# A decoder layer on eight cores: the order of work between the cross attention and the experts is changed

## The chip, the cores and the metric

The kernel runs on all 8 NeuronCores of one Trainium2 chip. Each core takes 4 of the 32 batch elements and all the weights, and the cores exchange nothing. The metric is the device time of the slowest core in microseconds (us), the median over runs.

A core has TensorE (PE in the profile, its weight loads PEld), VectorE (DVE), ScalarE (ACT), GpSimd (POOL) and SyncE (SP), which here only issues DMAs. Each engine carries out its own instructions in order, and they wait for each other through semaphores.

## What is computed

For each element (256 rows of 256 numbers), with `_layernorm` after every step:

```python
x = _layernorm(x + attn(x, Wq, Wf, Wi, g_weight, Wo))         # gated linear attention, 8 heads
x = _layernorm(x + xattn(x, ctx, w_kv, w_q, w_out1, w_out2))  # 16 heads of 64, softmax, then
                                                              # relu(out @ w_out1) @ w_out2, normalised
x = _layernorm(x + ffn(x, ...))

# ffn: a mixture of experts over all rows, E = 8, H = 512, K = 2
probs = softmax(xf @ gate_w + gate_b)
gates, expert_idx = top_k(probs, K)
h = relu(einsum('nc,ech->neh', xf, w1) + b1)
expert_out = einsum('neh,ehc->nec', h, w2) + b2
out = sum over the K chosen experts of gate * expert_out
```

## The kernel before, in words

The kernel is one program with three passes, whose engines' instruction streams are written out one behind the other: the linear attention over four elements, the cross attention over four elements, the experts over all 1024 rows of the core. Products with `hi` and `lo` parts (lines 61 to 63) compute one float32 product in three passes; a matrix has a rounded part `hi` (made by ScalarE) and a rest `lo = raw - hi` (made by VectorE).

**Cross attention.** Sixteen heads are taken as 8 pairs. For a pair, TensorE makes scores (L1179), VectorE their maxima (L1438), ScalarE the exponentials into the buffer E (L1365), VectorE the reciprocals of the sums, GpSimd divides (L1100, four instructions: two heads j by two tiles tt of 128 rows), TensorE transposes (L1202, unit `t{p},{tt}`), ScalarE and VectorE copy the two halves into PT, and TensorE weighs the values (L1214, unit `o{p}`). After the last pair come the head projection (unit `h`, 48 products), the output projection (`z`, L68), and on VectorE `centre`, `add_residual` and `normalise`, with a power on GpSimd (L1114) ahead of each of the last two.

**Routing.** The rows of element n are routed while element n + 1 is computed: transposed (`g`, L1246), multiplied by the gate (`l`, L1257), chosen on VectorE (`route_logits`, `route_choice`), counted (`r`, L1268), and given slots in a list of blocks of 128 rows, each of one expert. GpSimd then sends the rows to their slots in the tensor dispatched_rows by four indirect DMAs (`dispatch`, L1088). After three elements the first 5 blocks (`EARLY`) are full in any case, and VectorE fixes their order (`order_early`, which writes `o_block_rows`). The last element has no successor: it is routed inside the experts' pass, between the first blocks' work.

**Experts.** 23 blocks are taken in turn. GpSimd gathers a block (`gather`, L1888), TensorE transposes it (`fetch`, e_xps), ScalarE and VectorE split it (e_xbT), TensorE multiplies by w1 with the bias rows (`hidden`, e_hps), ScalarE rectifies, TensorE transposes (`hidden_transposed`, e_tps), multiplies by w2 (`results`, e_yps), and GpSimd scatters the result (`scatter`, L2002). The rounded parts of w1 are made per expert by `round_piece` on ScalarE and `rest_piece` on VectorE, in the last element of the cross attention. The biases go through DRAM as three bfloat16 parts (`store_biases`, `load_biases`) into the first three partitions of two tensors of rows, which GpSimd clears first (`clear_biases`).

All orders are written by hand; no planner moves anything.

## Time and profile before

| | |
|---|---|
| median of 3 runs | 497.41 us (497.14 to 514.68) |
| the profiled execution | 495.79 us |
| its slowest core, first to last instruction | 494.0 us |
| the other cores | 486.7 to 493.2 us |
| TensorE busy on the slowest core | 412.5 us (83%) |
| VectorE, ScalarE, GpSimd busy | 325.9, 205.7, 164.2 us |
| mean granted TensorE clock | 0.937 of full speed |

The profile shows one execution on its slowest core; times are us from the start of the span. The linear attention takes it to about 128, the four elements of the cross attention to about 355, the blocks to 469, and the sums and the last normalisation the rest. A busy share of TensorE counts modelled ends of pipelined instructions. The granted clock is 1.00 at full speed (2.4 GHz) and 0.50 at half (1.2 GHz).

### The profile page before, as it was taken

The numbers are of one execution on the slowest core, as the hardware profiler recorded it, in microseconds if no ns is written. First come the engines' busy times: TensorE is split into PE (matmuls) and PEld (weight loads), VectorE is DVE, ScalarE is ACT, GpSimd is POOL, SyncE is SP. The second block draws the span as 40 slices with busy tenths as digits, with TensorE's granted clock in tenths as the row PEclk, the third lists the DMA queues.
The fourth block names the chain that finished last, engine by engine and source line by source line (L and its number), as shares of the span: only waits on it lengthen the run. The fifth ranks groups of instructions, "written<-read, shape, count | busy, mean of one in ns | idle before, by whom it ended". The sixth has DMA issues, their size and how long they took to land.

```text
span 494.0 us, 8166 instructions; the slowest of 8 cores (486.7 to 494.0 us)
## 1 busy us (share of the span) xinstructions
PE 412.5 (83%) x2670; PEld 328.6 (67%) x2678; DVE 325.9 (66%) x840; ACT 205.7 (42%) x545; POOL 164.2 (33%) x276
## 2 busy tenths in 40 slices
PE   4398989878698999999999899984768799999800
PEld 3266667646686789766987688753656588788700
DVE  0959897965576755888388947888758255433344
ACT  4323335424268932875258624876121122222003
POOL 5300202010305511446034531545714545444312
PEclk9789999988699999999999999998879999999965
DMA  6871263424120001100110010698101212321062
GB/s 181 219 194 31 76 171 78 126 75 128 35 66 2 0 2 46 44 24 24 43 44 2 1 45 2 179 310 279 55 26 44 78 58 77 121 67 49 12 170 85
DMA packets 36484, 40.35 MB, mean 82 GB/s; under 512 B 4978, under 2 KB 31862, under 8 KB 36441
## 3 DMA queue, kind: packets, MB, share of 16 engines
q1 hardware_dynamic: 33468, 32.46, 23.3%
q0 software_dynamic: 2976, 7.38, 4.7%
q8 instruction: 23, 0.38, 0.3%
q14 instruction: 17, 0.14, 0.1%
HBM read 25.60 MB, written 11.47 MB: 75 GB/s over the span
## 4 chain that ended last, share of the span: by engine, by line
PE 47%; DVE 17%; issue 5%; DMA 4%; ACT 3%; POOL 3%; another core or an unknown queue 0%; SPq 0%; POOLq 0%; DVEq 0%; ACTq 0%
PE c_ring L61 6%; PE e_yps L68 6%; PE c_ring L62 5%; PE c_ring L63 5%; PE c_score L1179 4%; PE c_ring L1214 3%; PE c_ring L1202 3%; DVE c_top L1438 2%; PE e_hps L61 2%; PE e_tps L2074 2%; PE e_hps L63 2%; PE e_hps L62 2%; ACT c_E L1365 2%; PE g_grp L462 1%; POOL e_xb L1888 1%
## 5 line engine op out<-in xcount | busy, mean ns | idle before, releaser
L1100 POOL TENSOR_SCALAR c_E<-c_E,c_recip 128x256 f32<-128x256 f32 x128 | 59.3, 482 | 77.0 <-DVE c_recip L1444 77.0
L1365 ACT ACTIVATE c_E<-c_score,c_bias 128x256 f32<-128x256 f32 x128 | 59.0, 482 | 0.0
L68 PE MATMUL e_yps<-e_w,e_hT 128*128 x184 | 43.5, 379 | 0.0
L1202 PE MATMUL c_ring<-s_ident,c_E 128*128 128x128 f32 x256 | 35.9, 280 | 7.6 <-POOL c_E L1100 6.0
L1438 DVE TENSOR_REDUCE c_top<-c_score 128x4 f32<-128x1024 f32 x32 | 39.1, 1221 | 3.3 <-PE c_score L1179 3.1
L1202 PEld LDWEIGHTS c_ring<-s_ident,c_E 128*128 128x128 f32 x256 | 27.9, 142 | 16.9 <-POOL c_E L1100 11.7
L2002 POOL DMA_INDIRECT expert_shares<-e_y_sb,e_xb x23 | 24.6, 1068 | 40.2 <-DVE e_y_sb L2191 37.5
L1214 PE MATMUL c_ring<-c_PT,c_V 128*64 128x256 f32 x256 | 34.3, 393 | 4.2 <-issue 3.5
L68 PEld LDWEIGHTS e_yps<-e_w,e_hT 128*128 128x128 f32 x184 | 33.2, 190 | 3.9
L462 PE MATMUL g_grp<-g_level_x,g_level_k 128*128 128x256 f32 x128 | 31.3, 396 | 2.9 <-issue 2.9
L462 PEld LDWEIGHTS g_grp<-g_level_x,g_level_k 128*128 128x128 f32 x128 | 25.3, 199 | 9.5 <-issue 6.0
L2184 DVE COPY e_hT<-e_tps 128x512 f32<-128x512 f32 x23 | 15.9, 690 | 23.0 <-PE e_tps L2074 20.7
L1888 POOL DMA_INDIRECT e_xb<-dispatched_rows,o_block_rows x23 | 25.5, 1111 | 11.6 <-issue 6.8
L2135 ACT ACTIVATE e_xbT_hi<-e_xps 128x256 fp32r<-128x256 f32 x23 | 8.8, 384 | 48.0 <-PE e_xps L2044 36.1
L2141 ACT ACTIVATE e_h_f<-e_hps 128x512 f32<-128x512 f32 x23 | 13.8, 598 | 35.4 <-PE e_hps L63 30.7
L1365 ACT ACTIVATION_READ_ACCUMULATOR c_E<-c_score,c_bias 128x1 f32 x128 | 27.6, 215 | 0.0
L363 POOL TENSOR_TENSOR g_rms<-g_msq,s_neg_half 128x2 f32<-128x2 f32 x4 | 2.8, 698 | 74.0 <-DVE g_msq L748 74.0
L1357 ACT ACTIVATE c_PT<-c_ring 128x512 f32<-128x512 f32 x32 | 19.3, 603 | 16.5 <-PE c_ring L1202 16.5
L2191 DVE COPY e_y_sb<-e_yps 128x256 f32<-128x256 f32 x23 | 9.7, 424 | 24.6 <-PE e_yps L68 21.7
L1214 PEld LDWEIGHTS c_ring<-c_PT,c_V 128*64 128x64 f32 x256 | 16.0, 136 | 13.5 <-issue 5.2
L1433 DVE COPY c_PT<-c_ring 128x512 f32<-128x512 f32 x32 | 21.9, 684 | 4.0 <-PE c_ring L1202 3.3
L61 PE MATMUL e_hps<-e_w_hi,e_xbT_hi 128*128 x46 | 22.5, 489 | 2.1 <-DMA e_b_rows<-bias_rows 2.1
(265 smaller groups left out, 1156.5 us busy)
## 6 DMA issues: line engine op xcount, KB each, us to landing
e_w_raw<-in_L_ffn_w_dram SPq DMA_DIRECT2D x8, 512.0 KB, 10.6
e_w<-in_L_ffn_w_dram SPq DMA_DIRECT2D x8, 512.0 KB
dispatched_rows<-s_unfilled SPq DMA_DIRECT2D x1, 3036.0 KB, 16.2
c_wkv_raw<-in_L_xattn_w_kv_dram SPq DMA_DIRECT2D x4, 512.0 KB, 5.4
e_share<-expert_shares SPq DMA_DIRECT2D x8, 256.0 KB, 5.9
g_level_x<-g_level_q SPq DMA_DIRECT2D x16, 96.0 KB, 2.3
g_x_in<-in_x_dram SPq DMA_DIRECT2D x4, 256.0 KB, 7.2
g_base_x<-g_base_f SPq DMA_DIRECT2D x16, 64.0 KB, 2.1
```

The lines of the kernel that those rows point to most:

```text
L61: nc.tensor.matmul(out, w_at(w.hi), m_at(m.hi), start=first, stop=False, skip_group_check=True)
L62: nc.tensor.matmul(out, w_at(w.hi), m_at(m.lo), start=False, stop=False, skip_group_check=True)
L63: return nc.tensor.matmul(out, w_at(w.lo), m_at(m.hi), start=False, stop=last, skip_group_check=True)
L68: return nc.tensor.matmul(out, w, m, start=first, stop=last, skip_group_check=True)
L462: mm = nc.tensor.matmul(to[:, 256 * m:256 * m + 256], level_k[:, lev, c * T + b * P:c * T + b * P + P], level_x[:, lev, c, :, b * 64:b * 6 ...
L1100: ins = nc.gpsimd.tensor_scalar(e, e, recip[:, p % 4, j, tt:tt + 1], 1.0, ALU.mult, ALU.mult)
L1202: mm = nc.tensor.transpose(to[:, m * P:m * P + P], E[:, p % 4, j, tt, st * P:st * P + P], ident[:])
L1214: mm = nc.tensor.matmul(to[heads, 0:T], V[:, st, p, j, :], PT[:, p % 2, 2 * j + st, :], start=st == 0, stop=st == TT - 1, tile_position=(0 ...
L1365: ins = nc.scalar.activation(E[:, p % 4, j, tt, :], score[:, 2 * (p % 2) + j, tt, :], ACT.Exp, bias=bias[:, p % 4, j, tt:tt + 1], scale=SCALE,
L1438: dve.tensor_reduce(top[:, p % 4], score[:, 2 * (p % 2):2 * (p % 2) + 2], AX.X, ALU.max).then_inc(top_made, 1)
L1888: self.nc.gpsimd.indirect_dma_start(self.xb[:, position % self.XB, :], None, self.shared.dispatched, bass.IndirectOffsetOnAxis(self.router ...
L2002: nc.gpsimd.indirect_dma_start(shares, bass.IndirectOffsetOnAxis(xb[:, b % XB, D:D + 1].bitcast(I32), 0), y_sb[:, b % YB, :], None, bounds ...
```

## The change

Seven things are moved; no arithmetic is added or left out.

1. GpSimd divides both heads of a tile before the next tile and signals each tile; TensorE waits per tile.
2. In the last element VectorE's `order_early` and the rests of w1 change places with the copies of the last two heads: two rests stand between them, the block order behind them.
3. The rests of experts 6 and 7 are made by GpSimd, ahead of its first gathers.
4. The bias rows have a place of their own; they are cleared before the cross attention and loaded in element 0.
5. Of the 5 early gathers two stay ahead of the two powers, one goes between them, two behind.
6. In the experts' pass the first two hidden products and the transposes of the first stand ahead of the last element's `g`; one scatter goes behind the gathers of blocks 5 to 7; ScalarE and VectorE follow this order.
7. SyncE loads w1 ahead of the store of element 2 and the residual of element 3, and w2 behind them.

```diff
@@ SyncE, cross attention
             for i in range(B - 2):
                 inputs(i + 2, i)
+                if i == 0:
+                    experts.load_biases(sp)
                 store(i)
                 residual(i + 1)
+            sp.wait_ge(unit_ready, number(B - 1, "v3") + 1)
+            experts.load(sp, 0, 1)
             store(B - 2)
             residual(B - 1)
-            sp.wait_ge(unit_ready, number(B - 1, "v3") + 1)
-            sp.wait_ge(router.bias_stored, 16 * 2 * router.PARTS)
-            experts.load(sp)
-            sp.wait_ge(*heads_done)
-            experts.load_biases(sp)
+            experts.load(sp, 1, 2)
             store(B - 1)
@@ GpSimd, cross attention
             router.build(pool, shared.filled_all)
+            experts.clear_biases()
...
-                    for j in range(2):
-                        for tt in range(TT):
+                    for tt in range(TT):
+                        for j in range(2):
...
-                    ins.then_inc(normal, 1)
+                        ins.then_inc(normal, 1)
...
                 if i == B - 1:
+                    for e in range(experts.POOL_FROM, experts.NE):
+                        experts.pool_rest_piece(pool, e)
                     pool.wait_ge(router.sent, 16 * TOP * TT * i)
                     pool.wait_ge(router.ordered, 1)
-                    for b in range(router.EARLY):
+                    for b in range(2):
                         experts.gather(b)
-                    pool.wait_ge(*heads_done)
-                    experts.clear_biases()
                 for n in range(2):
                     pool.wait_ge(var_made, i * 2 + n + 2)
                     nc.gpsimd.tensor_tensor(rstd[:, n], var[:, n], neg_half[:], ALU.pow).then_inc(rstd_made, 1)
+                    if i == B - 1:
+                        for b in [2] if n == 0 else range(3, router.EARLY):
+                            experts.gather(b)
@@ TensorE, probabilities_transposed
-                pe.wait_ge(normal, n * PAIRS + p + 2)
                 for tt in range(TT):
+                    pe.wait_ge(normal, (n * PAIRS + p) * TT + tt + 2)
@@ VectorE, step of the last element
-                        elif p == 6:
-                            order_early(n - 1)
...
+                    if last and unit == f"o{PAIRS - 2}":
+                        for e in range(2):
+                            experts.rest_piece(ve, e)
                     if last and unit == f"o{PAIRS - 1}":
-                        for e in range(0, 7):
+                        order_early(n - 1)
+                        for e in range(2, experts.POOL_FROM - 1):
                             experts.rest_piece(ve, e)
@@ ExpertWeights
+    POOL_FROM = 6
...
-        self.b1_rows = over_heads.tensor("b1_rows", [P, NE, HID], BF16)
-        self.b2_rows = over_heads.tensor("b2_rows", [P, NE, D], BF16)
+        self.b1_rows = raw.tensor("b1_rows", [P, NE, HID], BF16)
+        self.b2_rows = raw.tensor("b2_rows", [P, NE, D], BF16)
...
+    def pool_rest_piece(self, pool, e):
+        pool.wait_ge(self.w_hi, e + 1)
+        self.rest_of(self.nc.gpsimd, e).then_inc(self.w1_lo_pool, 1)
@@ experts_pass: GpSimd, TensorE, ScalarE, VectorE
             scatter(0)
-            scatter(1)
             pool.wait_ge(router.sent, 16 * TOP * TT)
             for b in range(EARLY, XB):
                 gather(b)
+            scatter(1)
             scatter(2)
...
             hidden(0, expert[0])
+            hidden_transposed(0)
+            hidden(1, expert[1])
             last_element["pe_g"]()
-            hidden_transposed(0)
+            fetch(2)
             last_element["pe_l"]()
-            fetch(2)
-            hidden(1, expert[1])
             last_element["pe_r"]()
...
             rectify(0)
+            rectify(1)
             last_element["act_g"]()
+            copy_rows(2)
             last_element["act_exponentials"]()
-            copy_rows(2)
-            rectify(1)
...
-            weights.rest_piece(ve, 7)
+            weights.rest_piece(ve, weights.POOL_FROM - 1)
...
             last_element["logits"]()
+            rows_rest(2)
             last_element["choice"]()
-            rows_rest(2)
```

On VectorE, at the last heads of the last element, stood before (c_PT is a copy for weighing, c_oT_lo the rest of a head pair, o_waiting begins and o_block_rows ends the block order, e_w_lo is a rest of w1, c_stats begins `centre`):

```order
L1433 COPY c_PT<-c_ring 128x4x128 [waits c_unit_ready]
L1430 TENSOR_TENSOR c_oT_lo<-c_ring,c_oT_hi 128x256 [waits c_act_read]
L1623 TENSOR_TENSOR o_waiting<-r_count,o_ends 128x64
...
L1611 SCALAR_TENSOR_TENSOR o_block_rows<-o_block_f,o_row 128x5
L1631 SCALAR_TENSOR_TENSOR o_waiting<-o_order,o_waiting 128x64
L1433 COPY c_PT<-c_ring 128x4x128 [waits c_unit_ready,r_chain]
L1430 TENSOR_TENSOR c_oT_lo<-c_ring,c_oT_hi 128x256 [waits c_act_read] x2
L1903 TENSOR_TENSOR e_w_lo<-e_w_raw,e_w_hi 128x1024 [waits e_w_hi] x7
L1586 TENSOR_TENSOR r_is_high<-r_place,r_high 128x16
...
L1449 BN_STATS c_stats<-c_ring 128x6 [waits c_unit_ready,r_chain]
```

and stands now:

```order
L1437 COPY c_PT<-c_ring 128x4x128 [waits c_unit_ready]
L1434 TENSOR_TENSOR c_oT_lo<-c_ring,c_oT_hi 128x256 [waits c_act_read]
L1912 TENSOR_TENSOR e_w_lo<-e_w_raw,e_w_hi 128x1024 [waits e_w_hi] x2
L1434 TENSOR_TENSOR c_oT_lo<-c_ring,c_oT_hi 128x256 [waits c_act_read]
L1627 TENSOR_TENSOR o_waiting<-r_count,o_ends 128x64
...
L1615 SCALAR_TENSOR_TENSOR o_block_rows<-o_block_f,o_row 128x5
L1635 SCALAR_TENSOR_TENSOR o_waiting<-o_order,o_waiting 128x64
L1912 TENSOR_TENSOR e_w_lo<-e_w_raw,e_w_hi 128x1024 [waits e_w_hi,r_chain]
L1912 TENSOR_TENSOR e_w_lo<-e_w_raw,e_w_hi 128x1024 [waits e_w_hi] x2
L1590 TENSOR_TENSOR r_is_high<-r_place,r_high 128x16
...
L1453 BN_STATS c_stats<-c_ring 128x6 [waits c_unit_ready,r_chain]
```

The block order has gone from ahead of the last c_PT to behind the last head pair, and of seven rests two now stand ahead of that pair and three behind the block order.

On GpSimd, from the last dispatch DMA of element 2 to the first gathers behind the last element's dispatch, stood before (c_rstd is a power, expert_shares a scatter):

```order
L1088 DMA dispatched_rows<-r_rows,r_slot_103 2944x264
L1888 DMA e_xb<-dispatched_rows,o_block_rows 128x264 [waits r_ordered,r_sent]
L1888 DMA e_xb<-dispatched_rows,o_block_rows 128x264 x4
L1877 MEMSET e_b_rows 128x2048 [waits c_unit_ready]
L1877 MEMSET e_b_rows 128x1024
L1114 TENSOR_TENSOR c_rstd<-c_var,s_neg_half 128x2 [waits c_var_made] x2
...
L1088 DMA dispatched_rows<-r_rows,r_slot_103 2944x264
L2002 DMA expert_shares<-e_y_sb,e_xb 2048x256 [waits e_y_made] x2
L1888 DMA e_xb<-dispatched_rows,o_block_rows 128x264 [waits r_ordered,r_sent]
L1888 DMA e_xb<-dispatched_rows,o_block_rows 128x264 [waits r_ordered] x2
L2002 DMA expert_shares<-e_y_sb,e_xb 2048x256 [waits e_y_made]
```

and stands now:

```order
L1089 DMA dispatched_rows<-r_rows,r_slot_103 2944x264
L1912 TENSOR_TENSOR e_w_lo<-e_w_raw,e_w_hi 128x1024 [waits e_w_hi] x2
L1897 DMA e_xb<-dispatched_rows,o_block_rows 128x264 [waits r_ordered,r_sent]
L1897 DMA e_xb<-dispatched_rows,o_block_rows 128x264
L1115 TENSOR_TENSOR c_rstd<-c_var,s_neg_half 128x2 [waits c_var_made]
L1897 DMA e_xb<-dispatched_rows,o_block_rows 128x264
L1115 TENSOR_TENSOR c_rstd<-c_var,s_neg_half 128x2 [waits c_var_made]
L1897 DMA e_xb<-dispatched_rows,o_block_rows 128x264 x2
...
L1089 DMA dispatched_rows<-r_rows,r_slot_103 2944x264
L2019 DMA expert_shares<-e_y_sb,e_xb 2048x256 [waits e_y_made]
L1897 DMA e_xb<-dispatched_rows,o_block_rows 128x264 [waits r_ordered,r_sent]
L1897 DMA e_xb<-dispatched_rows,o_block_rows 128x264 [waits r_ordered] x2
L2019 DMA expert_shares<-e_y_sb,e_xb 2048x256 [waits e_y_made] x2
```

Two rests have come ahead of the gathers, the two memsets have gone, the powers stand among the gathers, and the second scatter stands behind three of them.

On TensorE, at the start of the experts, stood before (an e_hps<-e_w_hi,e_xbT_lo row is the last of a hidden product, e_tps the transposes of hidden rows; e_route<-s_ident,r_rows is `g`, e_route<-r_gate_w is `l`, e_route<-r_mask is `r`):

```order
L63 MATMUL e_hps<-e_w_hi,e_xbT_lo 128x512
L1246 MATMUL e_route<-s_ident,r_rows 128x128 [waits c_dve_read,r_x2_made]
L1246 MATMUL e_route<-s_ident,r_rows 128x128 x3
L2074 MATMUL e_tps<-s_ident,e_h_f 128x128 [waits e_h_made]
L2074 MATMUL e_tps<-s_ident,e_h_f 128x128 x3
L1257 MATMUL e_route<-r_gate_w,c_yg 128x8 [waits c_dve_read,c_act_read]
L1257 MATMUL e_route<-r_gate_w,c_yg 128x8 x3
L2098 TENSOR_LOAD r_expert_of
...
L63 MATMUL e_hps<-e_w_hi,e_xbT_lo 128x512
L1268 MATMUL e_route<-r_mask,r_earlier_token 128x24 [waits c_act_read,r_mask_made]
```

and stands now:

```order
L63 MATMUL e_hps<-e_w_hi,e_xbT_lo 128x512
L2092 MATMUL e_tps<-s_ident,e_h_f 128x128 [waits e_h_made]
L2092 MATMUL e_tps<-s_ident,e_h_f 128x128 x3
L2080 ISA [waits e_x_lo]
...
L63 MATMUL e_hps<-e_w_hi,e_xbT_lo 128x512
L1250 MATMUL e_route<-s_ident,r_rows 128x128 [waits c_dve_read,r_x2_made]
L1250 MATMUL e_route<-s_ident,r_rows 128x128 x3
L2116 TENSOR_LOAD r_expert_of
...
L2061 MATMUL e_xps<-s_ident,e_xb 128x128
L1261 MATMUL e_route<-r_gate_w,c_yg 128x8 [waits c_dve_read,c_act_read]
L1261 MATMUL e_route<-r_gate_w,c_yg 128x8 x3
L1272 MATMUL e_route<-r_mask,r_earlier_token 128x24 [waits c_act_read,r_mask_made]
```

The row transposes `g` have gone from behind the first hidden product to behind the second.

## Rows read from the trace of the kernel before

**Rows 1.** The page's head line: the slowest core's span.

```profile
span 494.0 us, 8166 instructions; the slowest of 8 cores (486.7 to 494.0 us)
```

**Rows 2.** Table of stretches: bounds, length, busy per engine, TensorE clock, DMA share, GB/s.

```profile
205.00:259.00 54.00, 52.03 (x423) 42.29 (x419) 39.80 (x106) 29.81 (x95) 20.81 (x40) 1.00 0.09 31
313.00:368.00 55.00, 39.89 (x285) 30.95 (x285) 42.59 (x118) 28.66 (x79) 28.52 (x43) 0.88 0.60 181
343.00:344.00 1.00, 0.43 (x3) 0.00 (x0) 0.12 (x1) 0.54 (x2) 0.00 (x0) 0.50 1.01 366
349.00:350.00 1.00, 1.00 (x8) 1.00 (x8) 1.00 (x2) 0.00 (x0) 1.00 (x1) 0.71 0.46 131
```

**Rows 3.** The chain of waits through the seam: start, length, what.

```profile
341.67 4.94 DMA dispatched_rows<-r_rows,r_slot
...
355.74 2.72 POOL e_b_rows L1877 x2
...
358.90 2.28 DMA e_b_rows<-bias_rows
...
361.66 0.90 PE e_hps L61
```

**Rows 4.** TensorE in order of time: start, length, instruction, idle before.

```profile
342.07 1.36 PE L1214 MATMUL c_ring<-c_PT,c_V 128*64 128x256 f32 x8 [3.50 <-issue]
344.36 0.58 PE L61 MATMUL c_ring<-c_oT_hi,c_w_hi 128*128 128x256 f32 x1 [0.93 <-DVE c_oT_lo L1430]
...
364.49 1.05 PE L1246 MATMUL e_route<-s_ident,r_rows 128*128 128x128 f32 x4
...
367.58 0.38 PE L2062 MATMUL e_hps<-e_b_rows,r_ones 128*128 x1
```

**Rows 5.** The chain of waits in element 0 and in element 1.

```profile
162.91 1.86 POOL c_E L1100 x4
164.82 1.09 PE c_ring L1202 x8
...
215.18 1.24 DVE c_top L1438
```

**Rows 6.** VectorE in order of time, seven places.

```profile
330.88 0.42 DVE L1555 TENSOR_TENSOR r_new<-r_have 128x64 f32<-128x64 f32 x1
...
337.58 0.21 DVE L1623 TENSOR_TENSOR o_waiting<-r_count,o_ends 128x64 f32<-128x64 f32 x1
...
341.27 0.69 DVE L1433 COPY c_PT<-c_ring 128x512 f32<-128x512 f32 x1
...
344.22 8.03 DVE L1903 TENSOR_TENSOR e_w_lo<-e_w_raw,e_w_hi 128x1024 fp32r<-128x1024 f32 x7
...
355.42 0.76 DVE L1449 BATCH_NORM_STATS2 c_stats<-c_ring 128x6 f32<-128x256 f32 x2 [2.23 <-PE c_ring L68]
...
367.51 0.17 DVE L1521 TENSOR_TENSOR r_logit<-e_route,r_gate_b 128x16 f32<-128x16 f32 x1 [0.28 <-PE e_route L1257]
...
371.51 0.22 DVE L1555 TENSOR_TENSOR r_new<-r_have 128x64 f32<-128x64 f32 x1
```

**Rows 7.** GpSimd's groups, forms apart: line, operation, count, busy, mean ns, idle before.

```profile
L359 POOL TENSOR_SCALAR g_k<-g_a 128x512 f32<-128x512 f32 x4 | 2.6, 650 | 7.8 <-ACT g_a L537 7.8
```

**Rows 8.** GpSimd in order of time, five places.

```profile
149.71 1.86 POOL L1100 TENSOR_SCALAR c_E<-c_E,c_recip 128x256 f32<-128x256 f32 x4 [16.04 <-DVE c_recip L1444]
...
347.43 1.22 POOL L1888 DMA_INDIRECT e_xb<-dispatched_rows,o_block_rows  x1 [4.78 <-DMA dispatched_rows<-r_rows,r_slot]
...
351.17 1.96 POOL L1888 DMA_INDIRECT e_xb<-dispatched_rows,o_block_rows  x1 [0.30 <-issue]
...
380.33 0.97 POOL L1088 DMA_INDIRECT dispatched_rows<-r_rows,r_slot  x1 [0.30 <-issue]
...
384.15 1.05 POOL L1888 DMA_INDIRECT e_xb<-dispatched_rows,o_block_rows  x1 [0.30 <-issue]
```

**Rows 9.** The page's DMA issues, gathers: count, median us from issue to landing.

```profile
e_xb<-dispatched_rows,o_block_rows POOLq DMA_INDIRECT x23, 2.8
```

More of the change, by code:

```diff
@@ L1891, in gather, with load @@
                                           oob_is_err=False).then_inc(self.xb_loaded[position % self.XB], 16)
-    def load(self, sp):
-        for n, (src, to) in enumerate(self.pieces):
+    def load(self, sp, first, last):
+        for n in range(first * self.NE, last * self.NE):
+            src, to = self.pieces[n]
             sp.dma_start(to, src).then_inc(self.loaded[n // self.together], 16)
@@ L2059, in hidden @@
                     pe.wait_ge(bias_loaded, 32)
-                    pe.wait_ge(weights.w1_lo, NE)
+                    pe.wait_ge(weights.w1_lo, weights.POOL_FROM)
+                    pe.wait_ge(weights.w1_lo_pool, NE - weights.POOL_FROM)
                 to = hps[:, b % 2, :]
```

5 lines of the change are left out of this document (4 added, 1 removed).

## The prediction, made before the run

> **What bounds the kernel now.** I read the page's head first, then the table of stretches, then the chain of waits, and last the engines' own timelines around the place that is changed. The profiled execution took 495.79 us, its slowest core 494.0 us of that [rows 1]; the median of the three runs shown is 497.41, so my sums are made against 495.79 and 1.62 us are added at the end. The table shows two kinds of stretch [rows 2]: in an element of the cross attention (205 to 259) TensorE is busy 52.03 of 54 us, but in the last element and the seam to the experts (313 to 368) only 39.89 of 55 us. Nearly all that the change touches lies in that seam.
>
> Through the seam the chain runs like this [rows 3]: the last dispatch of element 2 is issued at 341.67 and lands 4.94 us later, five gathers follow, then two memsets of 2.72 us on GpSimd, then the load of the bias rows for 2.28 us, and at 361.66 the first hidden product of the experts. After it the chain passes through the transposes of the last element's rows (364.49) [rows 4], the routing on VectorE (logits at 367.51) [rows 6] and the dispatch, to the first gather that needed that dispatch (384.15) [rows 8]. TensorE takes the blocks in order and stands before this gather (block 5), so the rest of the kernel is that gather plus a constant. **What the change is worth is how far it moves the gather of block 5**, and how far it shortens the elements before.
>
> **Half-pair order of the division.** GpSimd now finishes both heads of one token tile before the other tile, and TensorE may transpose the first tile while the second is divided. That can give at most the second half of TensorE's eight transposes per wait, half of 1.09 us less the overlap, 0.45 us, and only where GpSimd is on the chain. That is twice in element 0 (one of the two is at 162.91, followed by TensorE at 164.82) [rows 5]. In elements 1 and 2 VectorE carries the chain through that stretch (it takes over at 215.18) [rows 5]. I take 2 x 0.45 = 0.9 us gained; none is the lower bound, and 2.6 us the upper, if one wait more in each later element and two in the last were on the path.
>
> **The seam, step by step.** Before, VectorE computes the block order (3.7 us, from 337.58 to the copy at 341.27) between the last two heads' copies, and TensorE stands still for 3.50 us before the last head pair at 342.07 [rows 4, 6]. Now the head copies go first. The copy for weighing takes the block order's place at 337.58, the last head pair follows the one before it at about 338.6, and ScalarE has its copy at 340.3. But two weight rests, 8.03/7 = 1.15 us each [rows 6], now stand ahead of VectorE's rest of that pair; they can start at 339.8, so this rest comes at 342.1 to 342.5 and the head projection starts at 342.5, not 344.36 [rows 4]: 1.9 us earlier. At the old pace of the projection its result would be at 353.5, where VectorE's statistics started at 355.42 [rows 6].
>
> VectorE then has the block order 3.7, three rests 3.4 and the weights of element 2, 1.0 us (from the end of the seven rests at 352.25 to the idle time of 2.23 us before 355.42 [rows 6]): free at 350.6 if nobody slows it. Here the two rests moved to GpSimd matter. They start when the dispatch is issued, at about 343.6, in the middle of the block order. **Their own length** is in no row. One input of 512 columns takes 650 ns [rows 7], one of 256 columns 1.86/4 = 0.465 us [rows 5]: 1024 columns of one input would be 1.0 (by the slope) to 1.3 us (twice the 650 ns), which is the lower bound, and reading two tensors twice that, 2.0 to 2.6. I take 2.3 us each. The Trainium skill (GPSIMD Engine Reference, section Elementwise — side-by-side cycle accounting) has 4497 ns for a two-input operation on 2048 columns; halved, an estimate of 2.25 us, and the sum would be the same. **What they cost VectorE:** while GpSimd divided, VectorE's r_new at 330.88 took 0.42 us, against 0.22 at 371.51 with GpSimd idle [rows 6]: it lost 0.20 us, less than the 0.465 us of one division. I read this as waiting for the other engine's operation to end, so a 2.3 us operation stops VectorE for nearly all of it: 2 x 2.15 = 4.3 us. The bounds are 0 and 4.6; the mere proportion 0.20/0.42 would give 2.2. The Trainium skill (SBUF — State Buffer, section Who interferes with whom) says that a VectorE operation with two SBUF inputs and a GpSimd operation that reads SBUF exclude each other, the later one waiting for the whole of the earlier; the trace's rows agree in kind, and only with long operations would the difference to a proportional slowing show. With 4.3 us VectorE is free at 354.9, later than the 353.5 of the projection, so the statistics come only 0.5 us earlier than before. The 2 x 1.15 us that were taken off VectorE are paid nearly twice.
>
> From the statistics to the second block's transposes nothing changes. But the memsets and the bias load are gone from here, so the first hidden product follows at 359.2 and not at 361.66 [rows 3]: 2.5 us earlier. What hides the memsets now is GpSimd's 16.04 us of idleness before its first division [rows 8]; the load of the rows stands on SyncE's queue behind the inputs of element 2 and ahead of element 0's store, for which nothing waits before element 1 is normalised. Without that cover the 2.7 and 2.3 us would be paid in element 0 instead.
>
> **Then most of this is given back.** Before, the last element's rows were transposed right behind the first hidden product (364.49, 2.83 us after its start). Now two things stand ahead of them on TensorE: the transposes of block 0's hidden rows, which wait for ScalarE (0.9 us, of it 0.6 the rectify) and take 0.9 at half clock, and the second hidden product: it took 1.8 us at 367.58, with the clock back, and 2.8 like the first at half clock [rows 4]; I take 1.9. So 359.2 + 2.8 + 0.9 + 0.9 + 1.9 = 365.7, 1.2 us later than before. ScalarE's rectify of block 1 is ahead of its copy of the rows but overlaps the transposes, and one transpose fewer is in the way: gate to logits costs 2.6 where it cost 3.0, leaving 0.8 later; VectorE's rest of block 2, moved ahead of the choice, costs 0.1 more.
>
> **The scatter behind the gathers.** One scatter is taken from before the gather of block 5. That looks like 1.3 us, GpSimd's own time and 0.30 us of issue, but the last dispatch, issued at 380.33 and 2.8 us on its way [rows 8, 9], landed only at 383.15, and a gather comes 0.8 us after the landing (346.61, then 347.43 in the element before). So 383.95 instead of 384.15: 0.2 us gained. The bounds are 0 and 1.3.
>
> **At nothing:** the gathers of blocks 2 to 4 behind the powers (the rows of block 2 are needed only behind the gate transposes, 366; if the powers had to wait for one, it would cost the normalisation 1 us, and that has 2 us to spare before the transposes). The load of w1 starts with the same event as before; store and residual now stand behind it, each 256 KB at 366 GB/s [rows 2] 0.7 us, so w2 and perhaps the landing of the dispatch of element 2 come 1.4 us later. That is covered by the GpSimd rests and the block order, which hold the first gather to about 351; uncovered it would cost those 1.4.
>
> Sum: -0.9 (elements) + 0.8 + 0.1 - 0.2 = **-0.2 us**: 495.6 for the profiled execution, a median of 497.2.
>
> **Rivals.**
> 1. *VectorE is barely held by GpSimd* (the 2.2 us of the proportion, or less: it is free by 352.8). Then the projection ends the wait, statistics at 353.5, first hidden product at 357.7, rows transposed at 364.2, logits 0.6 us earlier than now: -0.9 - 0.6 + 0.1 - 0.2 = -1.6. If moreover VectorE is not held at all and the TensorE clock does not fall before the projection, whose 5.2 us at half clock (344.36 to 349.6 [rows 2, 4]) would take half, that is another 2.6 us: -4.2. For it: the pause shrinks from 3.5 + 0.9 us to 2.9, and the granted clock had fallen to 0.50 only at 343 [rows 2]. Against it: 2.9 us is still long, and a block order stretched by the rests on GpSimd takes all of that back. Medians 495.8 and 493.2.
> 2. *The rests on GpSimd decide, on the other side.* If one takes 3.5 us with VectorE shut out (the gather at 351.17 took 1.96 us under VectorE's rests, not 1.05 as at 384.15, so each can hold the other [rows 8]), VectorE is free 2.4 us later and everything behind it moves: +2.2, a median of 499.6. It turns slower than before from 2.4 us a piece on.
> 3. *Division order is worth more*, the 2.6 us, the seam as forecast: -1.9, a median of 495.5.
> 4. *The change does not do what it says*: TensorE gains nothing in the elements and the earlier first product is fully lost: +0.9 to +1.7 if the second product runs wholly at half clock; a median of 499.
>
> **How the numbers follow.** The forecast 0.42, rival 1 0.27, rival 2 0.15, rival 3 0.08, rival 4 0.08. The range takes in rival 1's far end and rival 2, and half a microsecond for what two sets of runs differ: 492.8 to 500.3. 2% is 10 us, about what a measurement of this kernel can tell from no change for certain, and no case here moves that much: faster 0.03, same 0.95, slower 0.02.
>
> **What would show it.** Right: the head projection starts 2 us earlier against the end of the last division; the two GpSimd rests of 2 to 2.6 us, and inside them one VectorE operation each of over 1.5 us; the first hidden product within 0.7 us of its transposes, with no DMA ahead; the last element's rows transposed behind two hidden products; the gather of block 5 released by the dispatch's landing. Wrong would be: VectorE's small operations of normal length inside the GpSimd rests, a projection wholly at the full clock, or elements 0 to 2 each shorter by over a microsecond.

## The result: about 2 us slower, where 0.2 us faster was forecast

| | before | after |
|---|---|---|
| median of 23 runs | 497.07 us | 499.09 us |
| ratio to before | | 1.0049, interval 1.0029 to 1.0069 |
| profiled execution, slowest core's span | 494.0 us | 499.2 us |
| mean granted TensorE clock of that core | 0.937 | 0.927 |

The ratio says 1.4 to 3.4 us slower. The time lies inside the range of the prediction, but its sign is wrong. On the chips of the experiments below most executions were disturbed (one die at a lower clock), so that few of their times can be compared, while the stretches of the traces repeat.

**How the traces are compared.** A core's start varies by more than the change is worth: the second power of element 0 stands at 193.4 to 195.9 us in the eight cores before and at 192.8 to 197.5 after. So all times below are taken from the end of GpSimd's last division (335.96 in core 2 before, 337.27 in core 0 after), core by core, as the median of eight cores with the extremes where they matter. From there the cores of the changed kernel lie within 0.25 us of each other up to the first hidden product (23.35 to 23.57); those of the kernel before spread more (24.47 to 26.25 there). Each row has its own median, so the rows do not add up exactly.

| from the end of the last division, us | before | after |
|---|---|---|
| head projection starts | 8.73 | 6.13 |
| VectorE's statistics | 19.47 | 19.17 |
| first power | 22.23 | 20.62 |
| first hidden product | 25.48 | 23.37 |
| last element's row transposes, `g` | 28.38 | 31.12 |
| logits | 31.25 (29.7 to 31.9) | 33.60 (31.8 or 33.6) |
| gather of block 5 issued | 48.17 | 49.25 |
| block 5 on TensorE | 51.08 (49.2 to 52.6) | 52.77 (51.2 to 54.9) |
| from there to TensorE's end | 79.03 (78.1 to 80.9) | 79.92 (78.2 to 85.8) |

Up to the first hidden product the changed kernel leads by 2.1 us. One step later, at `g`, it is 2.7 us behind. From one second power to the next an element takes 54.20 us after and 54.31 to 54.34 before. Inside element 0 there is more: from the first division of its second pair to that of its last it takes 20.58 us after and 21.20 before, in every core within 0.06.

The slowest core's table of stretches after, with the same columns as [rows 2]:

```profile
205.00:259.00 54.00, 51.90 (x424) 42.49 (x423) 39.96 (x106) 30.04 (x95) 20.76 (x40) 1.00 0.10 30
313.00:368.00 55.00, 41.05 (x285) 30.87 (x284) 45.41 (x115) 28.38 (x79) 31.93 (x45) 0.88 0.63 190
368.00:388.00 20.00, 14.84 (x72) 11.84 (x71) 12.84 (x61) 3.60 (x8) 6.31 (x6) 0.81 0.09 34
```

and the stretch from 368 to 388 of core 2 before:

```profile
368.00:388.00 20.00, 15.26 (x80) 11.69 (x80) 13.46 (x61) 3.66 (x8) 9.38 (x9) 1.00 0.16 55
```

Both are about equally busy there, but the granted clock is 0.81 after and was 1.00 before: TensorE lies at 1.2 GHz for part of the stretch in which it works off the early blocks (0.51 in the mean from 372 to 379).

VectorE in order of time, core 0 after, answering to [rows 6]:

```profile
342.93 0.42 DVE L1434 TENSOR_TENSOR c_oT_lo<-c_ring,c_oT_hi 128x256 fp32r<-128x256 f32 x1
343.26 0.22 DVE L1627 TENSOR_TENSOR o_waiting<-r_count,o_ends 128x64 f32<-128x64 f32 x1
343.52 5.39 DVE L1621 TENSOR_TENSOR_SCAN o_order<-o_waiting,o_positions 128x64 f32<-128x64 f32 x1
...
352.00 3.50 DVE L1912 TENSOR_TENSOR e_w_lo<-e_w_raw,e_w_hi 128x1024 fp32r<-128x1024 f32 x3
...
356.47 0.76 DVE L1453 BATCH_NORM_STATS2 c_stats<-c_ring 128x6 f32<-128x256 f32 x2
```

and GpSimd there, answering to [rows 8]:

```profile
343.03 0.97 POOL L1089 DMA_INDIRECT dispatched_rows<-r_rows,r_slot  x1 [0.30 <-issue]
344.02 4.73 POOL L1912 TENSOR_TENSOR e_w_lo<-e_w_raw,e_w_hi 128x1024 fp32r<-128x1024 f32 x2
352.72 1.45 POOL L1897 DMA_INDIRECT e_xb<-dispatched_rows,o_block_rows  x1 [3.98 <-DVE o_block_rows L1615]
```

A rest takes GpSimd 4.73/2 = 2.37 us. One small scan of the block order takes 5.39 us: VectorE stands still for 5.0 us, through both rests. Where no rest runs on GpSimd (e2 below, core 0) the same scan takes 0.35 us:

```profile
341.31 0.35 DVE L1621 TENSOR_TENSOR_SCAN o_order<-o_waiting,o_positions 128x64 f32<-128x64 f32 x1
```

TensorE in order of time, core 0 after, answering to [rows 4]:

```profile
363.23 0.63 PE L63 MATMUL e_hps<-e_w_hi,e_xbT_lo 128*128 x1
364.55 1.11 PE L2092 MATMUL e_tps<-s_ident,e_h_f 128*128 128x128 f32 x4 [0.69 <-ACT e_h_f L2159]
365.45 0.63 PE L2080 MATMUL e_hps<-e_b_rows,r_ones 128*128 x1
...
368.02 0.63 PE L63 MATMUL e_hps<-e_w_hi,e_xbT_lo 128*128 x1
368.44 0.75 PE L1250 MATMUL e_route<-s_ident,r_rows 128*128 128x128 f32 x4
...
373.94 0.20 PE L1272 MATMUL e_route<-r_mask,r_earlier_token 128*128 128x24 bf16 x1 [3.00 <-DVE r_mask L1546]
...
375.17 0.63 PE L2080 MATMUL e_hps<-e_b_rows,r_ones 128*128 x1
```

and the same place in core 3 of the same execution:

```profile
363.45 0.66 PE L2092 MATMUL e_tps<-s_ident,e_h_f 128*128 128x128 f32 x4 [0.69 <-ACT e_h_f L2159]
363.94 0.38 PE L2080 MATMUL e_hps<-e_b_rows,r_ones 128*128 x1
...
365.56 0.60 PE L1250 MATMUL e_route<-s_ident,r_rows 128*128 128x128 f32 x4
```

The second hidden product lasts from 365.45 to 368.44, 3.0 us, in core 0, where each step of it shows 0.63 us; in core 3 it lasts 1.6 us with the clock back. Five of eight cores are like core 0, and the slowest core sets the time. `g` stands behind it in both. Then TensorE waits 3.00 us for VectorE's choice, where before the second hidden product stood, and is at half clock again in its third (375.17). Before, in core 2, that wait was 1.11 us and the third product started at the full clock:

```profile
370.47 0.19 PE L1268 MATMUL e_route<-r_mask,r_earlier_token 128*128 128x24 bf16 x1 [1.11 <-DVE r_mask L1542]
...
371.46 0.38 PE L2062 MATMUL e_hps<-e_b_rows,r_ones 128*128 x1
```

This holds in every trace with the new start (the changed kernel and, below, e2, e7, e8, e9 and e14). In their 48 cores the second product, taken to the end of its last row, is 2.9 to 3.1 us long in 27 and 1.7 in 21, and the third, behind the wait of 3.0 us, 3.1 in all 48. In the kernel before, e1 and e13, with the old start, the second takes 1.7 us in all 24 cores and the third 1.7 to 2.4.

### The profile page after: what moved, and what is told of

Read it like the earlier page. It is cut to its first block, busy times and chain, and to the rows that moved or that the text cites. A ratio compares the mean times of both kernels' runs of the same rounds, so it can differ in the third digit from the quotient of the medians.

```text
span 499.2 us, 8205 instructions; the slowest of 8 cores (489.0 to 499.2 us)
## 1 busy us (share of the span) xinstructions
PE 411.2 (82%) x2678; PEld 328.0 (66%) x2678; DVE 331.9 (66%) x838; ACT 205.5 (41%) x545; POOL 168.7 (34%) x278
## 4 chain that ended last, share of the span: by engine, by line
PE 49%; DVE 17%; ACT 4%; DMA 4%; issue 4%; POOL 2%; SPq 0%; POOLq 0%; DVEq 0%; ACTq 0%
PE e_yps L68 6%; PE c_ring L61 6%; PE c_ring L62 5%; PE c_ring L63 5%; PE c_score L1183 5%; PE c_ring L1218 4%; PE c_ring L1206 3%; DMA e_xb<-dispatched_rows,o_block_rows 2%; ACT c_E L1369 2%; PE e_hps L63 2%; PE e_hps L62 2%; PE e_hps L61 2%; PE e_tps L2092 2%; DVE c_top L1442 1%; DMA e_share<-expert_shares 1%
## 5 line engine op out<-in xcount | busy, mean ns | idle before, releaser
L1218 PE MATMUL c_ring<-c_PT,c_V 128*64 128x256 f32 x256 | 33.8, 390 | 1.6 <-DVE c_PT L1437 1.6
L462 PE MATMUL g_grp<-g_level_x,g_level_k 128*128 128x256 f32 x128 | 29.9, 382 | 3.6 <-issue 2.8
L462 PEld LDWEIGHTS g_grp<-g_level_x,g_level_k 128*128 128x128 f32 x128 | 24.0, 190 | 10.2 <-issue 5.9
L1369 ACT ACTIVATION_READ_ACCUMULATOR c_E<-c_score,c_bias 128x1 f32 x128 | 27.7, 216 | 0.0
L61 PE MATMUL e_hps<-e_w_hi,e_xbT_hi 128*128 x46 | 24.0, 522 | 0.0
L61 PE MATMUL c_ring<-c_cT_hi,c_wkv_hi 128*128 128x256 f32 x64 | 20.3, 317 | 4.4 <-DVE c_cT_lo L1434 4.4
```

What stands on the lines that cost most here:

```text
L61: nc.tensor.matmul(out, w_at(w.hi), m_at(m.hi), start=first, stop=False, skip_group_check=True)
L462: mm = nc.tensor.matmul(to[:, 256 * m:256 * m + 256], level_k[:, lev, c * T + b * P:c * T + b * P + P], level_x[:, lev, c, :, b * 64:b * 6 ...
L1218: mm = nc.tensor.matmul(to[heads, 0:T], V[:, st, p, j, :], PT[:, p % 2, 2 * j + st, :], start=st == 0, stop=st == TT - 1, tile_position=(0 ...
L1369: ins = nc.scalar.activation(E[:, p % 4, j, tt, :], score[:, 2 * (p % 2) + j, tt, :], ACT.Exp, bias=bias[:, p % 4, j, tt:tt + 1], scale=SCALE,
```

## The experiments

Three theories. **1, the new start:** two hidden products and the first transposes ahead of `g` cost more at half clock than the earlier first product gains, and the open wait for the choice adds to it. **2, GpSimd's rests:** they stop VectorE, and all behind it. **3, the blocks:** what is won or lost ahead is made or unmade behind block 5, where a gather meets the load of the residual rows. All are read from the end of the last division; e4, e5, e13 and e14 are also compared in time.

**e1, old start.** The changed kernel with TensorE, ScalarE and VectorE in the old order at the start of the experts (TensorE's part of the edit):

```diff
             hidden(0, expert[0])
-            hidden_transposed(0)
-            hidden(1, expert[1])
             last_element["pe_g"]()
-            fetch(2)
+            hidden_transposed(0)
             last_element["pe_l"]()
+            fetch(2)
+            hidden(1, expert[1])
             last_element["pe_r"]()
```

> The changed kernel, with the experts' first steps back in their old order on TensorE, ScalarE and VectorE: the last element's row transposes right behind the first hidden product, the second hidden product between the gate and the counts. Times from the end of the last division, core by core; the changed kernel has its logits at 31.8 to 33.7 us there, the kernel before at 29.7 to 31.9. Theory 1 (the new start costs: two hidden products stand ahead of the row transposes at half clock, and the wait for the choice lies open): the transposes come at about 27 and the logits at about 30 in all cores, and the time falls by 2 to 3 us, to 496 to 497. Theory 2 (the rests on GpSimd cost, by holding VectorE): the statistics stay at 19.2, the logits gain at most 1 us, and the time stays at 498 or above. Theory 3 (the loss lies in the blocks, where a gather meets the load of the residual rows at about 420): nothing changes before block 5, or what changes is not seen at the end.

Measured: statistics 19.19, `g` 26.65, logits 29.50 (29.1 to 29.8), block 5 at 48.48. Core 2 of it, TensorE in order of time:

```profile
359.19 1.03 PE L1250 MATMUL e_route<-s_ident,r_rows 128*128 128x128 f32 x4
360.05 0.60 PE L2092 MATMUL e_tps<-s_ident,e_h_f 128*128 128x128 f32 x4
...
362.07 0.38 PE L2080 MATMUL e_hps<-e_b_rows,r_ones 128*128 x1
...
364.96 0.19 PE L1272 MATMUL e_route<-r_mask,r_earlier_token 128*128 128x24 bf16 x1 [1.11 <-DVE r_mask L1546]
...
365.95 0.38 PE L2080 MATMUL e_hps<-e_b_rows,r_ones 128*128 x1
```

The logits come 4.1 us sooner and block 5 4.3 us sooner than in the changed kernel, 2.6 us sooner than before. The second product now fills the wait for the choice (1.11 us left of 3.00), and it and the third run at the full clock here. Theory 1 holds in the trace.

**e2, all rests on VectorE** (`POOL_FROM = 8` instead of 6):

> The changed kernel, with the rests of experts 6 and 7 made by VectorE again (two ahead of the last head pair, five behind the block order, the last ahead of the residual). Theory 2: the scan of the block order takes 0.35 us instead of 5.4, the statistics come 16.6 us after the last division instead of 19.2, and everything behind them 2.6 us earlier; the time falls by about 2.5 us to 496.5. Theory 1: the statistics may come earlier, but the first hidden products run at half clock ahead of the row transposes all the same, so the logits stay later than 31 us after the last division and the time stays above that of the kernel before by a microsecond. Theory 3: no change at the end.

Measured: the scan is short again, the block order done at 9.36 (14.38 in the changed kernel), statistics at 16.42, first hidden product at 20.62: 2.75 us sooner, as theory 2 has it. The logits come at 28.7 to 31.2 (median 29.7, 3.9 sooner), block 5 at 49.27, 3.5 us sooner. Both theories are right, each for 3.5 to 4.3 us.

**e3 and e5, both edits together:**

> Both edits of the two runs above in one kernel: the old start of the experts, and all rests on VectorE. If theories 1 and 2 are both right and their costs lie on one path one behind the other, they add: statistics at 16.6, logits at about 27.5 us after the last division, a time near 494, faster than the kernel before by 3 us. If they cover each other the time is that of the better of the two single runs, about 496.5.

> The kernel of the run that had the old start of the experts and all rests on VectorE, once more, since its first chip gave no undisturbed run of the kernel before to compare with. In its trace the logits came 26.6 us after the last division, against 31.2 in the kernel before and 33.6 in the changed one. Theory 1 and theory 2 together expect the whole of it at the end: 4.6 us from the gate and 0.4 from the elements less than the kernel before, about 492, a ratio of 0.990. Theory 3 (what is gained ahead of the blocks is lost in them to late gathers) expects half of it or less, a ratio of 0.995 or above.

Measured, the same in both runs within 0.3 us: statistics 16.43, `g` 23.82, logits 26.51, block 5 at 45.50. The costs nearly add: the logits are 7.1 us ahead of the changed kernel, and e1 and e2 together would give 8.0. VectorE in e5, core 0:

```profile
343.07 5.77 DVE L1912 TENSOR_TENSOR e_w_lo<-e_w_raw,e_w_hi 128x1024 fp32r<-128x1024 f32 x5
...
349.80 0.76 DVE L1453 BATCH_NORM_STATS2 c_stats<-c_ring 128x6 f32<-128x256 f32 x2
```

The time of the whole kernel is 0.9935 of the kernel before, interval 0.9896 to 0.9973: 3.2 us faster, 1.3 to 5.2. The trace has it 5.6 us ahead at block 5 and 4.7 at TensorE's end. Theory 3 asked for 0.995 or above, theories 1 and 2 for 0.990, and the interval holds both: part of the lead may be lost in the blocks, and which part was not settled.

**e4, the kernel before with the bias rows alone** (their own place, cleared before the cross attention, loaded in element 0):

> The kernel before with one part of the change alone: the bias rows have their own place, are cleared before the cross attention and loaded in element 0. The first hidden product then comes about 2.5 us earlier (23 us after the last division, not 25.5), and the row transposes, which wait only for the normalised rows, about 1.2 us earlier: 0.8 to 1.2 us less, about 496. Against it: if the row transposes wait for VectorE's normalisation and not for the hidden product, nothing is gained, 497.

Measured: first power 20.95 instead of 22.23, first hidden product 23.69, `g` 26.88, logits 29.50, block 5 at 49.03: 1.75 us sooner at the logits, more than expected. The memsets had also stood ahead of the first power, and in the kernel before they held VectorE too: in all eight cores `c_var`, the variance that the power waits for, ends within 0.05 us of the end of the second memset, here in core 2 after 1.87 us, and 0.17 us is all it takes in e4.

```profile
356.61 1.87 DVE L1457 TENSOR_SCALAR c_var<-c_mv 128x2 f32<-128x2 f32 x1
```

The time does not show the gain: 0.999 of the kernel before, interval 0.994 to 1.004.

**e6, only the second hidden product put back** between the gate and the counts:

> The changed kernel with the second hidden product back between the gate and the counts, and the transposes of the first block's hidden rows still ahead of the last element's row transposes. It splits the 4.1 us that the logits lie later in the new start (33.6 against 29.5 us after the last division). If the second hidden product at half clock is the larger part (3.1 us of it), the row transposes come at about 28.1 and the logits at 30.5; if the wait for ScalarE's rectify and the first transposes are, they come at 29.5 or later and the logits at 31.5 or more.

Measured: `g` 28.13 (27.7 in three cores), 3.0 us sooner than in the changed kernel and 1.5 later than in e1. So the second product costs 3.0 and the first transposes with the wait for the rectify 1.5, the sizes expected for `g`. At the logits the expectation (30.5) held only in the three cores, at 30.1; in the other five they come at 31.8, since `g` and the gate run at half clock there (the gate 1.87 us, not 1.06). So at the logits the second product accounts for 1.8 of the 4.1 us in the median, and where the clock falls decides the rest.

**e7, the old order of the division:**

> The changed kernel with the old order of the division (both tiles of one head first) and one wait of TensorE per pair. The prediction gave the new order 0.9 us, all of it in element 0, with 0 and 2.6 as bounds. The traces show 54.20 us for an element in the changed kernel and 54.32 in the kernel before. If the new order does that, an element takes 54.32 again here, and element 0 is longer by 0.1 to 0.9 us; if another part of the change does it, it stays at 54.20. The seam from the last division on stays as in the changed kernel (logits at 31.8 or 33.6).

Measured: element 0 takes 21.19 us from its second to its last pair (20.58 with the new order), an element from power to power 54.29 (54.20), and behind the last division the projection comes at 6.53 (6.13) and the statistics at 19.57 (19.17), which I had not expected. The new order is worth 0.6 us in element 0, 0.1 in each of the other three and 0.4 in the last pair: 0.9 ahead of the last division and 1.3 in all. The logits come at 31.8 to 32.2 us in six cores and at 33.8 and 34.5 in two: the two modes are there, but the later one in fewer cores.

**e8, the kernel before with the new start alone:**

> The kernel before with the new start of the experts alone: two hidden products and the first transposes ahead of the last element's row transposes. Theory 1: the logits come 4 us later than in the kernel before, at about 35.3 us after the last division, and the kernel ends 4 us later. Against it: if the loss in the changed kernel needs the earlier first hidden product or the rests on GpSimd, the logits lie within 2 us of the kernel before, under 33.3.

Measured: first hidden product 25.01, `g` 32.76, logits 35.56 (32.6 to 36.1), block 5 at 56.73: 4.3 us later at the logits and 5.65 at block 5. The new start costs by itself, without any other part. The profiled execution took 502.02 us, where that of the kernel before took 495.79; these are single executions. The extra 1.3 us lies on GpSimd (core 0):

```profile
384.69 0.97 POOL L2002 DMA_INDIRECT expert_shares<-e_y_sb,e_xb  x1 [0.30 <-issue]
387.10 0.97 POOL L2002 DMA_INDIRECT expert_shares<-e_y_sb,e_xb  x1 [1.44 <-DVE e_y_sb L2191]
388.37 1.05 POOL L1888 DMA_INDIRECT e_xb<-dispatched_rows,o_block_rows  x1 [0.30 <-issue]
```

The second scatter waits 1.44 us for the result of block 1 (1.4 to 2.6 in the eight cores; before, 0.3 in six and 1.4 and 1.5 in two), and the gather of block 5 stands behind it.

**e9, the changed kernel with the second scatter ahead of the gathers; e11, the same in the kernel of e5:**

```diff
             scatter(0)
+            scatter(1)
             pool.wait_ge(router.sent, 16 * TOP * TT)
             for b in range(EARLY, XB):
                 gather(b)
-            scatter(1)
             scatter(2)
```

> The changed kernel with the second scatter again ahead of the gathers of blocks 5 to 7. The prediction gave that move 0.2 us, since the gather of block 5 would wait for the landing of the last dispatch anyway. From logits to that gather the kernel before takes 16.5 to 16.7 us in six cores, the changed kernel 15.7 to 16.4, the kernel before with the new start alone 18.2. If the new start makes the move needed (the second result comes too late on TensorE, and the scatter that waits for it would hold the gathers), this stretch is about 18.2 here, block 5 comes 1.5 to 2 us later than in the changed kernel. If the move is worth what was predicted, it is 16.4 to 16.7.

> The kernel with the old start and all rests on VectorE, with the second scatter ahead of the gathers. With the old start the second result should be ready in time, so the stretch from logits to the gather of block 5 grows only by the predicted 0.2 us, from 16.0 to 16.2 or at most 16.6. If it grows by 2 us here too, the move has its worth without the new start.

Measured, from logits to the gather of block 5: 18.03 in e9 (16.14 in the changed kernel), 16.64 in e11 (16.03 in e5). In e9 the second scatter waits 1.4 to 2.7 us in the eight cores, as in e8. With the new start the move is worth 1.9 us there and 1.6 at block 5; with the old start 0.6.

**e10, the kernel of e5 with all five early gathers ahead of the powers:**

> The kernel with the old start and all rests on VectorE, and all five early gathers ahead of the two powers. There the statistics come 16.4 us after the last division, the first power at 17.9 and the logits at 26.5. Five gathers from 12.1 on take until about 20.5, so the first power should wait for them and come at about 20.5: 2.6 us later, the logits at 28.5 to 29, block 5 later by 2 to 2.5 us. If the gathers do not stand in the way, the power stays at 17.9 and nothing else moves; the prediction put the spreading of the gathers at nothing.

Measured: first power 20.57 instead of 17.87, `g` 25.25 (23.82), logits 27.84 (26.51), block 5 at 47.18 (45.50). GpSimd in core 0:

```profile
347.43 1.82 POOL L1894 DMA_INDIRECT e_xb<-dispatched_rows,o_block_rows  x1 [5.57 <-DMA dispatched_rows<-r_rows,r_slot]
...
354.38 1.30 POOL L1894 DMA_INDIRECT e_xb<-dispatched_rows,o_block_rows  x1 [0.30 <-issue]
355.71 0.74 POOL L1115 TENSOR_TENSOR c_rstd<-c_var,s_neg_half 128x2 f32<-128x2 f32 x1
```

The power comes as soon as the last gather is out, 2.7 us late as expected; at the logits 1.3 us of it are left, less than the 2 expected, and 1.7 at block 5.

**e12, the kernel before with two rests on GpSimd alone:**

> The kernel before with two of the rests given to GpSimd behind the last dispatch of element 2, and nothing else. VectorE saves 2 x 1.15 us, and the two GpSimd operations of 2.37 us each run against VectorE's own rests instead of against the scan. If a two-input VectorE operation stands still for the whole of a GpSimd one, the statistics come 2.4 us later than in the kernel before (21.9 us after the last division, against 19.5) and a rest that is held takes 3.5 us; if they only slow each other in proportion, as 0.42 us stands to 0.22 under the division, they come within 0.5 us of 19.5.

Measured: first power 26.69 (22.23), logits 35.40, block 5 at 55.04: 4 us later. The statistics come only 0.4 us later, at 19.89. VectorE and GpSimd in core 0:

```profile
345.27 10.13 DVE L1910 TENSOR_TENSOR e_w_lo<-e_w_raw,e_w_hi 128x1024 fp32r<-128x1024 f32 x5
```

```profile
346.87 6.31 POOL L1906 TENSOR_TENSOR e_w_lo<-e_w_raw,e_w_hi 128x1024 fp32r<-128x1024 f32 x2 [3.62 <-ACT e_w_hi L1902]
353.33 1.88 POOL L1891 DMA_INDIRECT e_xb<-dispatched_rows,o_block_rows  x1 [0.15 <-issue]
...
360.52 2.72 POOL L1880 MEMSET e_b_rows<- 128x2048 f32 x2
363.18 0.75 POOL L1116 TENSOR_TENSOR c_rstd<-c_var,s_neg_half 128x2 f32<-128x2 f32 x1
```

Five rests of VectorE take 10.13 us instead of 5.77 (e5), two of GpSimd 6.31 instead of 4.73. One by one, all six of VectorE's (ns, shortest, median, longest):

```profile
L1910 DVE TENSOR_TENSOR e_w_lo<-e_w_raw,e_w_hi x6: 1211/1216/3412, 345.3 to 358.4; 128x1024 fp32r<-128x1024 f32 x6
```

Two are held, at 3.39 and 3.41 us, near the 3.5 expected of a full stop; the other four take 1.2 us. The excess on VectorE, 4.36 us, is nearly the whole of GpSimd's own 4.73, and slowing in proportion would have spread about 2.2: the two take turns. By the statistics alone the expectation would have read the other way (within 0.5 us of 19.5). The five take 2.1 us more than the seven did before (8.03 [rows 6]), but VectorE had 2.23 us of idleness ahead of the statistics [rows 6], which covered it: the expectation had left that out. The cost went to GpSimd's queue, where gathers, memsets and power stand behind the rests.

**e13 and e14, the old start and the changed kernel timed on one chip:**

> The changed kernel with the old start of the experts, once more, to be timed. In its trace block 5 came to TensorE 2.6 us sooner after the last division than in the kernel before and 4.3 us sooner than in the changed kernel. If the new start is what makes the change slower, the whole kernel is then faster than the kernel before: 2.6 us from the seam and 0.5 from the elements, 494, a ratio of 0.994, and 4 to 5 us faster than the changed kernel of the same call. If the ratio to the kernel before is 1.000 or above, something behind block 5 takes the difference and the start is not the cause of the time.

> The changed kernel itself, beside the run above on the same chip. Expected again 1.003 to 1.007 of the kernel before; in its trace the logits at 31.8 us after the last division in the cores where TensorE's clock is back for the second hidden product, and at 33.6 in the others, and block 5 on TensorE at 51.3 to 54.9.

Measured: e13 0.9976 (0.988 to 1.008), e14 1.0035 (0.996 to 1.011) of the kernel before. The order is the expected one, the intervals are too wide to show it: that undoing the start alone makes the whole kernel faster than the one before stays unproven in time. The traces repeat: block 5 at 48.47 in e13, at 52.36 in e14 (50.9 to 54.6), and in e14 the logits at 31.4 to 31.8 in four cores and at 33.6 in four.

**Not tried alone** is part 7, the order of SyncE's loads. In e5 the first gather, which waits for the dispatch, comes at 12.1 us; before it came at 9.0 to 11.9. In the changed kernel it comes at 15.4, held by the rests and the block order, so that the landing is covered as forecast.

## Why the prediction was wrong, step by step

| step | forecast | measured |
|---|---|---|
| new order of the division | -0.9, in element 0 | -0.9 ahead of the last division: -0.6 in element 0, -0.1 in each other; -0.4 more in the last pair (e7) |
| a GpSimd rest | 2.3 us | 2.37 us |
| VectorE held by the two | 4.3 us | 5.0 us |
| head projection | -1.9 | -2.6 |
| statistics | -0.5 | -0.3 (-0.4 by the division, +0.1 by the rest) |
| first hidden product | -2.5 | -2.1 |
| **second hidden product** | 1.9 us | **3.0 us in five cores of eight, 1.6 in three** |
| row transposes `g` | +1.2 | +2.7 |
| logits | +0.8 | +2.35 |
| scatter behind the gathers | -0.2 | -0.6 (e11), -1.9 with the new start (e9) |
| spreading the gathers | 0 | -1.3 at the logits (e10, on the kernel of e5) |
| block 5 on TensorE | +0.7 | +1.7 |

**The step that failed** is the price of the second hidden product. The prediction had both prices, 1.8 us with the clock back and 2.8 at half clock, and took 1.9. In the kernel before the clock was back for it at 367.58 [rows 4], but there it came 3 us after `g` and the gate, and behind more work of TensorE; now it follows the first one after a pause of 0.69 us, with 3.77 us of idleness ahead of the first. In five of eight cores the clock was not back, and in four of eight in e14. That is 1.1 us of the 1.5 by which `g` was missed; the rest is the start of the first hidden product (0.4).

**What the forecast had not seen** is the place the second product left. It had stood in TensorE's wait for the choice. Moved ahead, it leaves 3.00 us of idleness, the granted clock falls, and the third product runs at half clock in every core (3.1 us; 1.7 in most cores before). So TensorE becomes late for block 5 itself: from the gather's issue to TensorE's start it takes 3.51 us in the median with the new start (the changed kernel, e2, e7, e14) and 2.9 with the old one (e1, e5, e13). Before, TensorE stood waiting for the landing of block 5 (core 2, first line); in five cores of the changed kernel it comes to it straight from other work (core 3):

```profile
387.06 0.44 PE L2044 MATMUL e_xps<-s_ident,e_xb 128*128 128x128 f32 x2 [1.83 <-DMA e_xb<-dispatched_rows,o_block_rows]
```

```profile
385.69 1.89 PE L68 MATMUL e_yps<-e_w,e_hT 128*128 x8
387.42 0.38 PE L2061 MATMUL e_xps<-s_ident,e_xb 128*128 128x128 f32 x2
```

The prediction took that distance as fixed. In e8 and e9, where the gather itself comes later, it is 2.9 again. In the slowest core, 0, it is not TensorE that is late: there it waited for the landing until 4.76 us after the issue, and why is open.

Rival 4 had this size and this cause (the second product wholly at half clock, a median of 499), and got 8 chances in 100; its other half, that the elements gain nothing, did not happen, and the wait that opened behind it was in no rival. Rival 1 is refuted by the scan: GpSimd shuts VectorE out for the whole of its operations, and more fully than forecast. Rival 2's mechanism is real and costs 2.75 us at the statistics (e2), but most of that was in the forecast already: a rest took 2.37 us and not 3.5, and the stop was 0.7 us longer than forecast, of which the new division order gave back 0.4. The moves of the scatter and of the gathers, taken as worth nearly nothing, protect the rest: the first hides a wait that the new start makes longer (e8, e9), the second keeps the gathers from ahead of the power (e10).

**The sum against the time.** Medians of the cores give -0.9 ahead of the last division and +1.7 to block 5: +0.8. The time is that of the slowest core; the latest block 5 of the eight cores is 2.2 us later than before (54.87 against 52.64), which gives +1.3. Measured is 1.4 to 3.4, so the account ends just below it, and up to 2 us lie elsewhere and stay open. The stretch behind block 5 may hold some of it: it is 0.9 us longer in the one profile (79.92 against 79.03), but 79.51 in e14, 79.16 in e9 and 78.68 in e7, and also 79.53 in e12, a variant of the kernel before, so that no part of the change can be named for it.

On VectorE's stall the Trainium skill (SBUF — State Buffer, section Who interferes with whom) says that the engine that comes second waits for the whole instruction of the other. The traces agree: e12 has two rests of 3.39 and 3.41 us among others of 1.2, and the proportional slowing that the prediction kept as an end would have given 2.2 us where the changed kernel shows 5.0. The scan of 5.39 us goes further than one instruction: it stood through two. The prediction's estimate from the Trainium skill (GPSIMD Engine Reference, section Elementwise — side-by-side cycle accounting) was 2.25 us for a rest; the trace has 2.37.

## What to carry to other kernels

Before moving a piece of TensorE's work forward, look at what it filled where it was: a wait that it covered comes back (here 1.1 us grew to 3.0), and with it the fall of the clock, which made the next product 3.1 us long instead of 1.7. Price a piece of work behind a pause at half clock unless rows of the same place show it otherwise, and for a time set by the slowest of eight cores take the worse of two modes. Work given to GpSimd while VectorE reads two tensors cost VectorE all of GpSimd's time here: two rests of 1.15 us were exchanged for a stop of 5.0 us.

## What was not expected of the hardware

- The scan is recorded as starting at 343.52, half a microsecond before GpSimd's first rest (344.02), and would have been over by then at the 0.35 us that it takes undisturbed; it was held all the same, and through the second rest as well. The dispatch that GpSimd was issuing (343.03 to 344.00) did not do it: beside the same dispatch it took 0.35 us in e2. In e12, where VectorE's operations were long, the engines took turns instead. What decides this was not tried.
- Memsets on GpSimd, which only write, stopped VectorE as well. In the kernel before, `c_var` and the operation behind it wait for the end of the memsets in all eight cores (0.65 to 2.3 us for `c_var`, and 0.17 in e4 without memsets). The prediction took the memsets as GpSimd's own time alone.
- The same TensorE instructions at the same distance from the last division ran at half clock in some cores and at the full clock in others of one execution: logits at 31.8 or at 33.6 us and nothing between.
- GpSimd's gathers take longer beside VectorE's two-input operations, as already in [rows 8]: in e5 1.98 and 1.92 us at 345.52 and 347.81 beside VectorE's rests, and 1.00 at 358.07 with none running.
- In two cores of the changed kernel (0 and 2) TensorE still waited for the rows of block 5 4.8 us after the gather's issue instead of 2.9; in e14 three cores waited 4.0 to 4.6. The cause stays open.
